# A four-layer kernel in float32: the cluster stage, its MLP and the quantised convolution as whole float32 matmuls on quarters of the array

**Profile.** The page is one execution under the profiler, slowest core; times in us unless marked ns, Lnnn a source line. Parts: engine busy times, 40 slices in busy tenths (PEclk is TensorE's granted clock), DMA queues, the critical chain, the costliest instruction groups (busy, mean ns, idle before and its releaser), DMA issues.

```text
span 792.1 us, 10921 instructions
## 1 busy us (share of the span) xinstructions
PE 649.7 (82%) x3006; PEld 430.4 (54%) x3006; DVE 489.6 (62%) x1405; ACT 387.3 (49%) x824; POOL 257.6 (33%) x335
## 2 busy tenths in 40 slices
PE   5798859565899999999967898898999998674562
PEld 4567745265655555555535776794445444553441
DVE  6544487977777777787782467555433434377557
ACT  4232448536654444444425364455676666335355
POOL 7410153515055344443452000260433244133004
PEclk9976559755699999999986799967999999795695
DMA  3700000002254243342400000022212120000001
GB/s 101 142 1 0 1 0 1 1 1 54 47 120 104 63 107 84 76 105 55 107 13 22 0 1 1 1 45 59 82 54 79 54 78 29 1 0 1 0 1 53
DMA packets 24462, 34.56 MB, mean 44 GB/s; under 512 B 10920, under 2 KB 20160, under 8 KB 22304
## 3 DMA queue, kind: packets, MB, share of 16 engines
q1 hardware_dynamic: 24416, 33.98, 18.3%
HBM read 32.53 MB, written 1.44 MB: 43 GB/s over the span
## 4 chain that ended last, share of the span: by engine, by line
PE 60%; DVE 23%; ACT 7%; issue 4%; POOL 3%; DMA 1%; DVEq 1%; ACTq 0%; SPq 0%; POOLq 0%
PE ps L1702 12%; PE ps L2288 8%; PE ps L2272 8%; PE ps L1722 6%; PE ps L616 4%; PE ps L763 3%; DVE ST L499 2%; PE ps L2388 2%; PE ps L897 2%; DVE tok_split L611 1%; DVE U L599 1%; PE ps L788 1%; PE ps L1989 1%; PE ps L1307 1%; PE ps L2011 1%
## 5 line engine op out<-in xcount | busy, mean ns | idle before, releaser
L1409 POOL TENSOR_TENSOR out_acc<-out_acc,tok_tmp 128x512 f32<-128x512 f32 x80 | 103.7, 1296 | 219.9 <-DVE tok_tmp L1616 120.9
L1702 PE MATMUL ps<-tokT,w 128*128 128x512 f32 x512 | 137.9, 415 | 3.1 <-DVE hid_buf L1611 2.2
L1702 PEld LDWEIGHTS ps<-tokT,w 128*128 128x128 f32 x512 | 92.7, 193 | 55.3 <-issue 24.3
L1668 ACT ACTIVATE act_buf<-ps 128x512 f32<-128x512 f32 x128 | 76.0, 597 | 93.6 <-PE ps L1702 89.7
L616 PE MATMUL ps<-ident,tok_split 128*128 128x128 f32 x224 | 45.1, 368 | 42.2 <-DVE tok_split L611 33.4
L2272 PE MATMUL ps<-tokT,w 128*128 128x512 f32 x256 | 70.1, 417 | 2.1 <-ACT hid_buf L2250 2.1
L2272 PEld LDWEIGHTS ps<-tokT,w 128*128 128x128 f32 x256 | 47.1, 195 | 30.0 <-ACT hid_buf L2250 14.7
L519 POOL TENSOR_TENSOR nmean<-mean2x,neghalf 128x8 f32<-128x8 f32 x24 | 6.2, 260 | 172.2 <-DVE var L506 172.1
L616 PEld LDWEIGHTS ps<-ident,tok_split 128*128 128x128 f32 x224 | 36.9, 193 | 46.1 <-DVE tok_split L611 23.6
L1611 DVE TENSOR_TENSOR hid_buf<-act_buf,ps 128x512 f32<-128x512 f32 x64 | 43.3, 683 | 20.1 <-ACT act_buf L1668 16.5
L1611 DVE TENSOR_TENSOR tok_split<-act_buf,ps 128x512 f32<-128x512 f32 x64 | 43.5, 687 | 18.6 <-ACT act_buf L1668 18.0
(11 more groups left out here) (473 smaller groups left out, 1243.8 us busy)
## 6 DMA issues: line engine op xcount, KB each, us to landing
disp_all<-disp_dram SPq DMA_DIRECT2D x32, 512.0 KB, 6.2
disp_all<-disp_dram SPq DMA_DIRECT2D x32, 256.0 KB, 3.9
w_raw<-in_L_ffn_w SPq DMA_DIRECT2D x4, 512.0 KB, 7.6
XIN<-in_x SPq DMA_DIRECT2D x4, 256.0 KB, 3.4
w_raw<-in_L_ffn_W SPq DMA_DIRECT2D x2, 512.0 KB, 5.6
out<-XIN SPq DMA_DIRECT2D x4, 256.0 KB, 2.2
fc_raw<-in_L_conv_upfc_w SPq DMA_DIRECT2D x1, 512.0 KB, 4.8
w<-in_L_ffn_w SPq DMA_DIRECT2D x1, 512.0 KB, 10.8
```

What stands on the lines that cost most here:

```text
L1409: pool.tensor_tensor(out_acc[:, :], out_acc[:, :], weighed[p % 2], ALU.add).then_inc(mm["acc"].sem, 1)
L1668: act.activation(act_buf[e % 2][:, :], ps[:, e % 2, :], ACT.Silu).then_inc(mm["act"].sem, 1)
L1702: last = pe.matmul(ps[:, 2 * k + e % 2, :], w12[:, part, k, EXPERT1[e], :], tokT[:, bass.ts(i, CHUNK)], start=(part == 0), stop=(part == 1))
```

**Starting point.**

| what | value |
|---|---|
| median of 3 runs | 791.96 us (790.21 to 794.68) |
| the profiled execution | 793.96 us, span 792.1 us |
| PE busy, share of the span | 649.7 us, 82% |
| DVE busy | 489.6 us, 62% |
| ACT busy | 387.3 us, 49% |
| POOL busy | 257.6 us, 33% |
| chain that ended last | PE 60%, DVE 23%, ACT 7%, issue 4%, POOL 3% |
| 38 to 66 us (cluster stage) | PE 24.98, DVE 12.76, ACT 9.50 us busy; clock 0.74 |
| 83 to 108 us (temporal MLP) | PE 22.42, DVE 15.37, ACT 16.13 us busy; clock 0.50 |
| 683 to 707 us (last convolution) | PE 24.00, DVE 12.25, ACT 7.86 us busy; clock 0.97 |

**Task.**

```python
# layer 0: x = x + conv0(ln_c(x))
xn = l2norm(feature, axis=1)
sa = softmax(conv2d(xn, conv_up_w, conv_up_b, 1), axis=1)          # 3x3, 64 -> 32
up = einsum('nkl,ncl->nkc', sa_flat, x_flat) - sum(sa_flat, -1)[:, :, None] * centroids[None]
up = l2norm(up, axis=2).reshape(N, K * C)
up = l2norm(up, axis=1) @ upfc_w.T + upfc_b
nf = concatenate([feature, up_map], axis=1)
h = relu(conv2d(nf, t1_w, t1_b, 0))                                 # 1x1, 128 -> 64
return relu(conv2d(h, t2_w, t2_b, 0))                               # 1x1, 64 -> 64
...
# layer 3: x = x + conv3(ln_c(x))
wq = clip(round(w / scale), -7, 7) * scale                          # per output channel
return conv_general_dilated(x, wq, (1, 1), ((1, 1), (1, 1)))        # 3x3, 64 -> 64
```

**Change tried.** The split into float32r halves is dropped in the cluster stage, the MLP and the last convolution. Activations and weights stay whole float32. Two images share the 128 rows (64 channels each), so a transpose takes two token tiles at once, and a group has four transposes in place of eight. A convolution tap is issued as four matmuls of 64 rows and 256 columns, one for each row half (r) and column half (q) of the array; in the cluster stage the nine taps are further dealt to two 32-column strips (part). Each result is a bank of its own per row half. The MLP is issued in the same quarters, with channels on the partitions, and four transposes bring its output back. The sum of cluster weights becomes a matmul against ones instead of 64 columns of ones beside the tokens. GpSimd takes both powers in one instruction and the scaling of the features. The image borders are cleared again by GpSimd between stages, since the padded buffers are now used in two layouts. Cut to its core:

```diff
+            def power(g):
+
+                pool.wait_ge(*m["c0_var"](g + 1))
+                plink(pool.tensor_tensor(pow_out[:, g, :, :], pow_in[:, g, :, :],
+                                         neghalf[:, 0:2 * TG].rearrange("p (a t) -> p a t", a=2), ALU.pow))
+                pool.tensor_tensor(unit_scale[:, g * TG:(g + 1) * TG], pow_out[:, g, 0, :], pow_out[:, g, 1, :],
+                                   ALU.mult).then_inc(m["c0_scale"].sem, 1)
+
+            def feature(g):
+
+                pool.wait_ge(*m["c0_xc"](g + 1))
+                pool.tensor_tensor(U[:, g * TG:(g + 1) * TG, :], tok_tmp[g % 2][:, :, :], bc(pow_out[:, g, 0, :], C),
+                                   ALU.mult).then_inc(m["c0_fs"].sem, 1)
+            power(0)
             for g in range(G):
+                if g + 1 < G:
+                    power(g + 1)
+                feature(g)
+
...
             def norm(g):
 
                 sl = slice(g * TG, (g + 1) * TG)
-                src = X[:, sl, :]
-                xc, us, xs, xn = tok_tmp[g % 2], tok_split[g % 2], unit_split[g % 2], unit_tok[g % 2]
-                vlink(ln_center(dve, g, src, xc[:, :, :]))
-                dve.wait_ge(*m["c0_rstd"](g + 1))
-                vlink(dve.tensor_tensor(U[:, sl, :], xc[:, :, :], bc(rstd[:, sl], C), ALU.mult))
+                xc = tok_tmp[g % 2]
                 if g >= 2:
-                    dve.wait_ge(*m["c0_ft_ps"](2 * (g - 1)))
-                split(dve, us, U[:, sl, :], m["c0_fs"])
-                dve.wait_ge(*m["c0_rstd2"](g + 1))
+                    dve.wait_ge(*m["c0_fs"](g - 1))
+                ln_center(dve, g, X[:, sl, :], xc[:, :, :]).then_inc(m["c0_xc"].sem, 1)
+                dve.wait_ge(*m["c0_xc"](g + 1))
+                dve.wait_ge(*m["c0_scale"](g + 1))
                 if g >= 2:
                     dve.wait_ge(*m["c0_up"](g - 1))
-                    dve.wait_ge(*m["c0_xt_ps"](2 * (g - 1)))
-                vlink(dve.tensor_tensor(xn[:, :, 0:C], U[:, sl, :], bc(rn[:, sl], C), ALU.mult))
-                split(dve, xs, xn[:, :, 0:C], m["c0_xs"])
+                dve.tensor_tensor(unit[g % 2][:, :, :], xc[:, :, :], bc(unit_scale[:, sl], C), ALU.mult).then_inc(m["c0_xs"].sem, 1)
...
+            def units(g):
+
+                pe.wait_ge(*m["c0_xs"](g + 1))
                 if g == 0:
                     pe.wait_ge(s_cu[1], 1)
                     pe.wait_ge(s_t[1], 1)
+                else:
+                    pe.wait_ge(*m["c0_xp"](g))
+                for i in range(4):
+                    last = pe.transpose(ps[:, 1, i * P:(i + 1) * P], pair(unit[g % 2], 2 * i), ident[:, :])
+                last.then_inc(m["c0_xt_ps"].sem, 1)
+
...
+            def conv(g):
+
+                xp = padded_pair[g % 2][:, :, :].rearrange("p q (y x) -> p q y x", x=PADW)
+                pe.wait_ge(*m["c0_xp"](g + 1))
                 if g >= 1:
-                    pe.wait_ge(*m["c0_ft"](2 * g))
-                transpose_tiles(pe, tok_split[g % 2], (0, 1), m["c0_ft_ps"])
-                pe.wait_ge(*m["c0_xs"](g + 1))
+                    pe.wait_ge(*m["c0_cv"](g))
+                for step in range(5):
+                    for part in range(2):
+                        t = 5 * part + step
+                        if t == 9:
+                            continue
+                        dy, dx = t // 3, t % 3
+                        for q in range(2):
+                            for r in range(2):
+                                cols = slice((2 * q + part) * K0, (2 * q + part + 1) * K0)
+                                last = pe.matmul(ps[cols, 2 + r, 0:PIX], w_cu_t[half(r), t, :],
+                                                 xp[half(r), q, dy:dy + H, dx:dx + W], start=(step == 0), stop=(t in (4, 8)))
+                last.then_inc(m["c0_cv_ps"].sem, 1)
...
+            def pool_up(g):
+
+                if g == 0:
+                    pe.wait_ge(s["consts"], NCONST)
+                pe.wait_ge(*m["c0_sa"](g + 1))
+                for q in range(2):
+                    at = slice((2 * g + q) * C, (2 * g + q + 1) * C)
+                    for h in range(2):
+                        t = 4 * q + 2 * h
+                        pe.matmul(ps[:, 7, at], pair(unit[g % 2], t), pair(assign[g % 2], t), start=(h == 0), stop=(h == 1))
+                        last = pe.matmul(ps[:, 5, at], ones[:, :], pair(assign[g % 2], t), start=(h == 0), stop=(h == 1))
+                last.then_inc(m["c0_up"].sem, 1)
+
...
-            def conv(g):
-                xp = padded_img[g % 2][:, :, :].rearrange("p b (y x) -> p b y x", x=PADW)
-                for j in range(2):
-                    pe.wait_ge(*m["c0_xp"](2 * g + j + 1))
-                    if g == 0:
-                        pe.wait_ge(s["xt_done"], G)
-                        pe.wait_ge(s_cu[2], 1)
-                    else:
-                        pe.wait_ge(*m["c0_cv"](2 * (g - 1) + j + 1))
-                    for t in range(9):
-                        dy, dx = t // 3, t % 3
-                        last = pe.matmul(ps[0:C, 4 + j, :], w_cu[:, t, :, :].rearrange("p h k -> p (h k)"),
-                                         xp[:, 2 * j:2 * j + 2, dy:dy + H, dx:dx + W], start=(t == 0), stop=(t == 8))
-                    last.then_inc(m["c0_cv_ps"].sem, 1)
-
...
+            def hidden(g):
+
+                if g >= 2:
+                    pe.wait_ge(*m["t_h"](g - 1))
+                for r in range(2):
+                    for q in range(2):
+                        last = pe.matmul(ps[half(q), T_HID[g % 2][r], 0:PIX], t1a_t[half(r), :],
+                                         tokP[half(r), (2 * g + q) * PIX:(2 * g + q + 1) * PIX], start=True, stop=True)
                 last.then_inc(m["t_h_ps"].sem, 1)
 
-            def outp(j):
-                g = j // 2
-                pe.wait_ge(*m["t_hs"](j + 1))
-                if j % 2 == 0:
-                    if g >= 2:
-                        pe.wait_ge(*m["t_o"](g - 1))
-                    else:
-                        pe.wait_ge(*m["c0_cv"](2 * G))
-                for t in range(4):
-                    o = (j % 2) * 4 + t
-                    for part in range(2):
-                        last = pe.matmul(ps[:, 4 + g % 2, o * C:(o + 1) * C], mlp_split[j % 2][:, t * P:(t + 1) * P],
-                                         t2[:, part, :], start=(part == 0), stop=(part == 1))
+            def outp(g):
+
+                pe.wait_ge(*m["t_h"](g + 1))
+                if g >= 1:
+                    pe.wait_ge(*m["t_o"](g))
+                for q in range(2):
+                    for r in range(2):
+                        last = pe.matmul(ps[half(r), 4 + q, 0:PIX], t2_t[half(q), :], mlp_hid[g % 2][half(q), r, :], start=True, stop=True)
                 last.then_inc(m["t_o_ps"].sem, 1)
+
+            def back(g):
+
+                pe.wait_ge(*m["t_o"](g + 1))
+                if g >= 2:
+                    pe.wait_ge(*m["x1"](g - 1))
+                for q in range(2):
+                    for h in range(2):
+                        last = pe.transpose(ps[:, g % 2, (2 * q + h) * P:(2 * q + h + 1) * P],
+                                            mlp_out[g % 2][:, q, h * P:(h + 1) * P], ident[:, :])
+                last.then_inc(m["t_b_ps"].sem, 1)
             hidden(0)
...
         def q_vector(dve):
 
-            chunk_splits(dve, m["q_u"], m["q_fs"], m["q_ft_ps"], (2, 3))
-            for j in range(NCHUNK):
-                sl = slice(4 * j, 4 * j + 4)
-                dve.wait_ge(*m["q_t_ps"](j + 1))
-                dve.tensor_reduce(out_sum[:, :, :], ps[:, 4 + j % 2, :].rearrange("p (t h c) -> p t c h", h=2, c=C), X_AXIS,
-                                  ALU.add).then_inc(m["q_ta"].sem, 1)
-                dve.wait_ge(*m["q_ta"](j + 1))
-                dve.tensor_tensor(X[:, sl, :], X[:, sl, :], out_sum[:, :, :], ALU.add).then_inc(m["x7"].sem, 1)
-                dve.wait_ge(*m["x7"](j + 1))
-                if j % 2 == 1:
-                    ln_stats_of(dve, j // 2, m["x7"], m["i_var"], per=2)
+            for g in range(G):
+                xs = X[:, g * TG:(g + 1) * TG, :]
+                dve.wait_ge(*m["q_t_ps"](g + 1))
+                dve.tensor_tensor(xs, xs, ps[:, 6 + g % 2, :].rearrange("p (t c) -> p t c", c=C), ALU.add).then_inc(m["x7"].sem, 1)
+                ln_stats_of(dve, g, m["x7"], m["i_var"])
 
...
             def tr(g):
 
-                pe.wait_ge(*m["q_fs"](g + 1))
-                if g >= 1:
-                    pe.wait_ge(*m["q_xp"](2 * g))
-                transpose_tiles(pe, tok_split[g % 2], (0, 1), m["q_ft_ps"])
-
-            def conv(j):
-
-                g, jj = j // 2, j % 2
-                xp = padded_img[g % 2][:, :, :].rearrange("p b (y x) -> p b y x", x=PADW)
-                pe.wait_ge(*m["q_xp"](j + 1))
-                if j >= 2:
-                    pe.wait_ge(*m["q_cv"](j - 1))
+                pe.wait_ge(*m["q_u"](2 * g + 2))
+                if g >= 2:
```

(128 more changed lines are left out.)

271 lines of the change are left out of this document (109 added, 162 removed).

**After the run.** The edit saved 5.0% of the run time.

The changed kernel takes 752.8 us (median of 4 runs, 750.75 to 753.68) against 791.09 us in the runs made beside it: a ratio of 0.9504, 95% interval 0.9468 to 0.9541. It is 38 us faster, where 28 were forecast; the time lies in the range.

The account below looks back on a forecast made before the run. The prediction took TensorE to bound all three places. Savings of 14 us in the cluster stage, 9 in the MLP and 5 in the last convolution made 28 us, hence 764 us, range 742 to 806.

Parts of the forecast that it names:

- The price of a slot: Both convolutions: 256 columns of whole float32 cost 0.49 us at full clock; nine slots of four quarters make 4.4 us a group.
- The way to the other side: Convolution groups: the quarters don't run together, column halves showing no gain; about 815 us with two at a time; slower 0.25.
- The 815 us given for two at a time: Whole kernel, if only two quarters run together: 8.8 us a last convolution group, cluster groups as much, about 815 us.
- 14 us forecast: Cluster stage: 3.5 us less a group, mostly from half the transposes and three fewer VectorE passes ahead of them; 14 in all.
- the sum: Whole kernel: savings in the cluster stage, MLP and last convolution, together 28 us, giving 764 us.
- 9 forecast: MLP: a group falls from 5.9 to 3.0 us on TensorE; 2.3 kept, as VectorE's statistics then limit; 9 us in all.
- The 5.9 us that the prediction gave a group before: MLP before the change: TensorE's cost of a group, 2 x (1.20 + 1.75) = 5.9 us.
- 5 forecast: Last convolution: loses transposes, the sums over halves and two splits, 5 us less.

**Why the prediction was right, and where its sizes were off.**

**The main cause.** The kernel became 38 us faster (752.8 against 791.1 us, ratio 0.9504) because the cluster stage lost 18.4 us, the MLP 11.0 and the last convolution 6.3. Dropping the float32r halves takes passes off VectorE (busy 30 us less) and transposes and weight columns off TensorE (39 us less), and in the two convolutions it pays because matmuls on different quarters of TensorE's array run together. With the same matmuls issued one quarter after the other in the two convolutions the kernel took 867.11 us, 114 us more than as changed and 75 more than before the change; some 50 of these are TensorE's lower clock in the last convolution, an estimate (its four groups took 26.04 us each at the 1.2 GHz level, and eight transposes took 1.97 us at that level and 1.04 at the higher one). With only two row halves as neighbours it took 779.75 us, with only column strips 774.0, both less than the 792.01 before (one execution each). So whole float32 on quarters is a loss one quarter at a time, and a gain when neighbours in the queue lie on different quarters. In the MLP the order was not tried.

**The price of a slot was wrong, and the error was hidden by another.** The prediction took a whole float32 matmul of 256 columns as 0.49 us at full clock, worked out from a 128-column one, and let four run together, 4.4 us a convolution group. For the last convolution 4.12 us came out. For the cluster stage it was 2.36 us at full clock: eight tiles of 64x32 are neighbours there, not four, and a lone one costs 0.275 us (36 of them 9.90 us, at full clock). A lone 64x64 one cost 0.72 us at the 1.2 GHz level (36 of them 26.04 us), where the prediction had 0.98. So the price was too high; why, no run shows. On the other side the overlap is not whole: two row halves gained 1.81 times (which hidden weight loads alone could explain), four column strips 2.68, the eight tiles 4.19.

**The way to the other side fell.** The prediction feared that column halves don't overlap, since eight float32r matmuls of 128x64 on alternating column halves had taken 1.94 us, "no less" each than full-width ones. That reading was off: 0.24 us is a sixth less than 0.29, though no halving. With only column strips as neighbours, whole float32 taps took 3.70 us a cluster group against 9.90 one at a time. So 64 rows in whole float32 gained far more than 128 rows in float32r had; which of the two differences matters was not tried. The 815 us given for two at a time don't follow from its own price either: 4.4 us more in each of eight groups is 35, so 799, and the other 16 are not worked out. With two at a time the kernel took 779.75 us. The Trainium skill ("TensorE: Matmul & The Clock Gate", "Measured speedup vs the span model") gives 3.07 times for four row tiles and 2.38 for three column tiles, of 32 rows or 32 columns and with 512 columns streamed: the direction agrees with the 1.81 and 2.68 here. Its span, one matmul and about 4 ns for each further tile, does not: eight tiles would then take little longer than the 0.275 us of one, and they took 0.52 us (2.36 us over 4.5 rounds).

**The cluster stage: 14 us forecast, 18.4 measured, and VectorE's part was not sized.** The prediction named the dropped passes of VectorE without a price and thought of VectorE as half idle (12.76 of 28 us busy; in the MLP, where it said the same, VectorE and ScalarE were busy 61 and 65%). With the five passes a group put back into the changed kernel (a scaling, two copies, two subtractions), their results unused, the kernel took 764.91 us, 12.1 us more, and the stage ended 10.0 us later. Of these 10.0 some 1.8 are a collision with GpSimd's scaling, which the kernel before didn't have (a pass of 0.69 us took 1.57, a copy of 0.43 took 1.31). The passes cost more than their share of VectorE's busy time says, because they stand in the hand-off: 3.85 us ahead of the first transposes, 3.2 us of longer waits before the third and fourth group, and then 3.1 us in which the convolutions of these groups run at a lower clock (3.31 and 4.49 us in place of 2.36). So the passes may be up to about half of the 18.4 us; what they cost in the kernel before was not measured.

**The clock in the cluster stage was not in the sum.** The kernel before ran most of its stage at the lower level: eight transposes took 1.04 us in its second group and 1.97 in the others, the pooling of a group 1.97 us at best and 3.5 at the end. Against its own fastest rows its transposes, convolutions and pooling lost some 11 us, against their own the changed kernel's groups some 6, most of it in its first two convolutions (4.49 and 4.36 us in place of 2.36). By this estimate about 5 of the 18.4 us are the clock. The two shares overlap, since the passes put back also lowered the clock (0.79 in place of 0.97 from 31 to 52 us). What remains is left for fewer transposes and shorter convolutions and pooling, and no run splits it.

**The MLP: 9 forecast, 11.0 measured.** The step was right: TensorE's work on a group became less than VectorE's adding and statistics, and the chain moved to VectorE at 2.64 us a group. The 5.9 us that the prediction gave a group before added up times that overlap; by the starts of the matmuls it was 5.4 to 5.5. The cluster vectors before it gave 1.7 us that were not counted. No run took the MLP apart.

**The last convolution: 5 forecast, 6.3 in its stretch.** With that stage alone put back as before, the kernel took 758.24 us, 5.4 us more, and the stretch was 35.6 us again instead of 29.3. About 3.5 us of it come before the convolution: it starts 7.05 us after the experts' last transposes, 10.5 before. By the two timelines 1.2 us of this are gone by the time ScalarE normalises (its pass starts 5.07 us after these transposes in place of 6.27), since VectorE no longer has a split to do ahead of the statistics (0.8) and GpSimd is done sooner behind them (0.4); the other 2.3 lie in the copies to the padded images and in eight transposes of the next group, 1.94 us long, that stood ahead of the convolution.

**What the sum did not hold.** 4.5 us of the difference of the two profiled spans lie in layer 2, which nobody changed, and 2.0 us are lost in the last stage. The same layer 2 code took from 108.6 to 115.7 us over the kernels of this study, with TensorE's clock rising sooner or later in it. Of the whole difference some 4 us may therefore go to the place in time, not to the edit, and no single run here can say more closely.

**What to carry to other kernels.**

When small matmuls sit on parts of the array, put matmuls on different parts next to each other in the queue; the same work cost 2.36 to 9.90 us by order alone, so the order is to be checked in the trace first when a split into tiles doesn't pay. Judge an engine's work by whether another engine waits behind it, not by its busy share: VectorE was busy 48% from 31 to 52 us in the changed kernel's cluster stage, and 2.98 us of its passes in each of four groups, put back, cost 10 us there. Before two groups of matmuls are compared, look at the clock that each was granted: eight transposes took 1.04 or 1.97 us in one and the same stage. And compare the unchanged stages before a gain of a few microseconds is put down to an edit.

**What the runs showed of the hardware.**

- The order by single quarters held TensorE at the 1.2 GHz level for the whole of the last convolution: granted clock 0.50 in each of four windows of 25 to 26 us from 671 to 779 us, with PE shown busy all the time. By pairs the same work came to full clock in its first group (0.73, then 1.00). In the cluster stage single 64x32 tiles came from 0.50 (14.3 to 20 us) to 0.89 (20 to 27.7) within the first group and had 1.00 in the other three. A busy engine by the profile is thus not always one that is granted full clock; why one case stays low was not settled.
- The record of the clock did not fit the times at the start of some traces. In the changed kernel it gives 1.00 from 12.5 to 27 us, but four transposes took 1.11 us there, as long as in the order by single quarters at a recorded 0.50, where 0.66 us is their time at 1.00.
- What bounds four or eight quarters together is open: a record took 57 ns with 64-column tiles (4.12 us over 72) and 33 ns with 32-column ones (2.36 over 72), so the narrower tiles went faster. Weight loading would fit this, but no run isolated it.
- With the passes back, a VectorE pass that began at 14.73 us beside GpSimd's scaling of the features (14.71 us, 1.04 us long) took 1.57 us; the same pass with GpSimd idle took 0.69. The three other GpSimd scalings of that trace also fall on a VectorE pass that is 0.7 to 0.9 us longer than its like. It can fall on the other side too: in the changed kernel a scaling that began at 30.51 us, beside a VectorE pass of 30.49 us that took its usual 0.69, lasted 1.58 us itself.
